# Widths of the busy products around the first product of the condition network

## The diff under test

The busy products ahead of the first product go from four of 512 columns to two of 512 and one of 128. Those behind it go from 512 and 256 columns to 512 and 128. The later calls of `keep_busy` stay.

```diff
             pe.wait_ge(s_busy, 1)
-            keep_busy(TW, TW, TW, TW)
+            keep_busy(TW, TW, P)
             pe.wait_ge(s_first, 16)
             nc.tensor.matmul(ps[:, HB, 0:B], cond[:, C_W0:C_W0 + HID], cond[:, C_EMB:C_EMB + B],
                              start=True, stop=True).then_inc(s_cmm, 1)
-            keep_busy(TW, HW)
+            keep_busy(TW, P)
             pe.wait_ge(s_cond, 16)
             pe.wait_ge(s_cact, 1)
             nc.tensor.matmul(ps[:, HB, 64:64 + B], cond[:, C_W1:C_W1 + HID], h1[:, :],
```

## The computation

```python
h = gelu(embedding @ W0 + b0)          # (32,128) @ (128,128)
h = gelu(h @ W1 + b1)
att = softmax(h @ W2 + b2)             # (32, 8)
agg_w = einsum('bk,koi->boi', att, weight)
agg_b = att @ bias_k
c = einsum('boi,bih->boh', agg_w, x) + agg_b[:, :, None]   # x: (32, 64, 1024)
t = c.reshape(2048, 1024)[:, perm].reshape(2048, 16, 64)
t = gelu(einsum('bhd,hdm->bhm', t, up))                    # m = 256
t = einsum('bhm,hmd->bhd', t, down).reshape(2048, 1024)[:, argsort(perm)]
out = x + t.reshape(32, 64, 1024)
```

## Where the time went without the edit

| what | us |
|---|---|
| median of 3 runs (lowest to highest) | 152.87 (152.83 to 152.87) |
| the profiled execution's own time | 152.87 |
| its span in the trace | 151.1 |
| TensorE matmul busy | 145.5 (96%) |
| VectorE busy | 79.5 (53%) |
| ScalarE busy | 70.2 (46%) |
| GpSimd busy | 62.6 (41%) |
| TensorE's share of the chain that ended last | 95% |

### Profiler output for the unedited kernel

The page is one execution under the profiler, slowest core; times in us unless marked ns, Lnnn a source line. Parts: engine busy times, 40 slices in busy tenths (PEclk is TensorE's granted clock), DMA queues, the critical chain, the costliest instruction groups (busy, mean ns, idle before and its releaser), DMA issues.

```text
span 151.1 us, 6200 instructions
## 1 busy us (share of the span) xinstructions
PE 145.5 (96%) x2815; PEld 80.5 (53%) x2815; DVE 79.5 (53%) x130; ACT 70.2 (46%) x78; POOL 62.6 (41%) x69
## 2 busy tenths in 40 slices
PE   6999999999999999999999999999999999999990
PEld 3474555656666666676666666666643333332340
DVE  2153365665556656555776566855643344444330
ACT  3777554333555533345522553245555555555530
POOL 2713625345553343554225533022345555552242
PEclk9999999999999999999999999999999999999998
DMA  4564997445569586568988777523044454444113
GB/s 114 163 186 142 242 323 261 152 140 165 190 109 263 194 282 218 159 198 278 261 219 235 257 226 193 222 74 140 20 127 141 154 176 161 139 143 139 69 69 139
DMA packets 12153, 26.75 MB, mean 177 GB/s; under 512 B 1632, under 2 KB 6112, under 8 KB 12128
## 3 DMA queue, kind: packets, MB, share of 16 engines
q0 software_dynamic: 5632, 18.88, 40.1%
q1 hardware_dynamic: 6352, 7.48, 16.1%
q10 hardware_dynamic: 144, 0.00, 0.1%
HBM read 15.86 MB, written 10.49 MB: 174 GB/s over the span
## 4 chain that ended last, share of the span: by engine, by line
PE 95%; ACT 1%; DVE 1%; POOL 1%; issue 1%
PE ps L589 37%; PE ps L612 35%; PE ps L560 7%; PE ps L538 6%; PE ps L621 2%; PE ps L510 2%; PE ps L432 2%; ACT L291 1%; PE ps L533 1%; POOL out L264 1%; PE ps L472 0%; PE ps L456 0%; PE ps L484 0%; ACT expd L291 0%; DVE busy L321 0%
## 5 line engine op out<-in xcount | busy, mean ns | idle before, releaser
L316 ACT ACTIVATE hid<-ps 128x1024 f32<-128x1024 f32 x64 | 62.1, 1021 | 70.1 <-PE ps L589 70.1
L589 PE MATMUL ps<-t,up_w 64*64 64x512 f32 x512 | 62.5, 590 | 0.0
L612 PE MATMUL ps<-hid,dn 64*64 64x512 f32 x480 | 61.0, 594 | 0.0
L264 POOL DMA_INDIRECT out<-g,idx x32 | 31.1, 971 | 69.0 <-DVE g L401 66.7
L401 DVE TENSOR_TENSOR g<-ps,g 128x512 f32<-128x512 f32 x60 | 41.3, 689 | 30.3 <-PE ps L612 29.9
L589 PEld LDWEIGHTS ps<-t,up_w 64*64 64x64 f32 x512 | 21.8, 134 | 19.2 <-issue 19.1
L612 PEld LDWEIGHTS ps<-hid,dn 64*64 64x64 f32 x480 | 18.6, 134 | 16.8 <-issue 8.0
L359 DVE COPY xp<-ps 128x512 f32<-128x512 f32 x22 | 15.2, 692 | 20.8 <-PE ps L538 20.2
L560 PEld LDWEIGHTS ps<-mix_w,xp 64*64 64x64 f32 x768 | 18.6, 134 | 9.6 <-issue 7.1
L538 PEld LDWEIGHTS ps<-cond,g 64*64 64x64 f32 x672 | 16.6, 134 | 9.0 <-issue 9.0
L373 DVE TENSOR_TENSOR t<-ps,mix_b 128x512 f32<-128x512 f32 x24 | 16.4, 683 | 3.7 <-PE ps L560 3.7
(11 more groups left out here) (49 smaller groups left out, 27.4 us busy)
## 6 DMA issues: line engine op xcount, KB each, us to landing
x_nat<-xn SPq DMA_DIRECT2D x4, 512.0 KB, 4.9
t_dram<-t_nat SPq DMA_DIRECT2D x8, 256.0 KB, 4.8
mix_b<-bias_dram SPq DMA_DIRECT2D x3, 256.0 KB, 5.3
up_w<-up_l SPq DMA_DIRECT2D x1, 512.0 KB, 6.0
dn<-down_l SPq DMA_DIRECT2D x1, 512.0 KB
out<-g,idx POOLq DMA_INDIRECT x32
up_w<-up_l SPq DMA_DIRECT2D x2, 128.0 KB, 2.4
dn<-down_l SPq DMA_DIRECT2D x2, 128.0 KB, 3.6
```

The costliest lines, as they stand in the source:

```text
L264: pool.indirect_dma_start(out=out, out_offset=bass.IndirectOffsetOnAxis(ap=idx[:, c, q:q + 1], axis=0), in_=g[:, c, q, :], in_offset=None) ...
L316: nc.scalar.activation(hid[:, r % 2, c, :, :], ps[:, HB + 2 * c:HB + 2 * c + 2, :], ACT.Gelu).then_inc(s_gelu, 1)
L589: last = nc.tensor.matmul(ps[half(j), HB + 2 * n + e, :], up_w[half(e), c, n * P + j * DH:n * P + (j + 1) * DH], t[half(e), r % T_RING, :] ...
L612: last = nc.tensor.matmul(ps[half(e), YB + i, :], dn[half(i), c, e, n, :], hid[half(i), r % 2, n, e, :], start=(n == 0), stop=(n == MC - 1))
```

## Timing with the edit

Slower: a run takes 0.75% more time than it did.

| | before | after |
|---|---|---|
| median, us (22 executions each) | 152.87 | 154.33 |
| lowest to highest | 152.82 to 154.15 | 152.65 to 155.00 |
| executions under 153.6 | 21 | 5 |
| the profiled execution's own time | 152.87 | 154.81 |
| its span in the trace | 151.1 | 153.0 |

The ratio after to before is 1.0075, 95% interval 1.0056 to 1.0094. The profile is of an execution of the upper group.

What follows compares the result with a forecast made beforehand. The prediction took the condition network's serial chain, then TensorE's stream, as the bound. An earlier first product (0.25) and narrower products behind it (0.07) gave 0.32 us off 152.87: 152.55 us, range 152.2 to 153.0.

Steps and rivals of the forecast that it cites:

- What bounds the kernel: Until about 7.3 us the condition network's serial chain, then TensorE's stream; an earlier network start should move the end by as much.
- The first product 0.25 us earlier: Network start: fewer busy columns stream until about 2.42 us, weights land at 2.72, first product ends near 3.36, 0.25 earlier.
- The rest of the chain keeps its lengths: Chain behind the first two products: lengths unchanged, so the gains of 0.25 and 0.07 us reach the end.
- 1.2 columns per ns: Busy products' streaming rate at the clock's lower level, read from a later row of 2304 columns in 1.92 us.
- The narrower products behind it, 0.07 us: Between first and second product: 128 columns less save 0.11 us at most, of which 0.07 was taken.
- I take the clock to rise where it did: TensorE's clock: its rise to the higher level stays at about 7 us despite less activity ahead.
- The rival: Clock rises one stretch later; transposes and aggregation from 7.3 us run at half speed, costing about 1.3 us; slower chance 0.20.

## Looking back

### Why the prediction was wrong

The prediction was 152.55 us, a gain of 0.32, from a first product 0.25 us earlier, 0.07 from the narrower products behind it, and a clock that rises where it did. The measured median is 154.33 us against 152.87.

- **What bounds the kernel: right.** It was said that TensorE's stream follows the condition network and that a shift ahead of it reaches the end whole. The first up product came 1.91 us later in the profiled execution (13.86 us in place of 11.95), and its span is 1.9 us longer.
- **The first product 0.25 us earlier: right; that all of it reaches the end: not shown.** It was forecast to end near 3.36 us, bound by the landing of its weights; it ended at 3.36 and had ended at 3.61. "The rest of the chain keeps its lengths" did not hold in full. In the late execution that was profiled, the weight-spreading product waited for the busy products behind the third product (they end at 7.21 us) and no longer for the softmax, and started 0.13 to 0.20 us earlier. In the five early executions of the changed kernel the gain is 0.17 us from lowest to lowest (152.82 to 152.65) and 0.10 from median to median (152.87 to 152.77); none of them was profiled. The forecast also read 1.2 columns per ns from 2304 columns in 1.92 us, a row in which the clock already rises; wholly at the lower level the record of the same columns reads 2.10 us. That the reading came out right is luck; the figure itself is right, since 512 columns took 0.43 us from one weight load to the next.
- **The narrower products behind it, 0.07 us: worth nothing.** The second product waits for the first Gelu and not for them: with those behind narrowed alone its weight load began at 4.05 us, as before. From the end of the first product to the end of the second it is 1.08 us with either width. The kernel with this narrowing alone took 152.91 us, a ratio of 1.0015 (0.9994 to 1.0036).
- **"I take the clock to rise where it did": this step failed, and it decides the outcome.** Main cause: with two busy products of 512 columns and one of 128 ahead of the first product, in place of four of 512, TensorE's clock stays at its lower level (1.2 GHz) past the network in most executions, 17 of 22. In the profiled one it rose at 13.08 us in place of 6.96, and nearly everything from the weight-spreading product to the first up product ran at that level: 6.65 us (7.21 to 13.86) in place of 4.61 (7.34 to 11.95). The network's start takes back 0.13 of these 2.04.

The fewer busy products ahead of the first product, with those behind it as before, gave 154.32 us. Over all kernels that were run, the columns ahead of the first product sort the executions into early (under 153.6 us) and late. The columns behind are those up to the second product; the last column is the rise of the clock in the one execution of each kernel that was profiled, and that execution's time:

| kernel | columns ahead, behind | early | rise, us (time, us) |
|---|---|---|---|
| before, in all comparisons | 2048, 768 | 64 of 68 | 6.96 (152.87) |
| only those behind narrower | 2048, 640 | 9 of 11 | 11.33 (154.22) |
| as many ahead, begun 0.4 us earlier | 2048, 768 | 10 of 12 | 12.78 (154.94) |
| three of 512 ahead | 1536, 768 | 4 of 12 | 12.51 (154.55) |
| 512, 512, 128 ahead: the changed kernel | 1152, 640 | 5 of 22 | 13.08 (154.81) |
| the same, those behind as before | 1152, 768 | 0 of 5 | 12.14 (154.39) |
| the same, another 512 behind | 1152, 1280 | 0 of 4 | 11.48 (154.31) |
| the same, first product held back | 1152, 768 | 3 of 12 | 8.00 (153.30) |

In the two executions with a rise at 6.96 and 8.00 us the time is under 153.6, in the six with a rise from 11.33 us on it is above, and but for the kernel with 0.2 us more outside its span (154.94 us) a later rise goes with a longer time throughout. The other executions are told early or late by their time alone.

Neither the gap ahead of the first product (three of 512 leave none) nor the network's place in time (held back by 0.25 us it is still mostly late, moved forward by 0.2 us it is mostly early) explains this alone; what is left is the streaming that was taken from the first microseconds. Whether the columns ahead of the first product count by themselves, or all of them up to the second, is not shown: the kernel with another 512 behind still has 384 fewer in all than before, and ran four times. With 1536 and with 1152 columns ahead the shares (4 of 12, 5 of 22) cannot be told apart.

That the rise varies is what the Trainium skill, "TensorE: Matmul & The Clock Gate", Part 1, leads one to expect: it has the lower level as the default, lifted by activity, at a point that varies by half a microsecond either way from run to run, since the hardware's watching does not start anew with the kernel. The rows here agree that it varies, but by far more: 6.96 to 13.08 us over eight traces of eight kernels that differ only in their start, and the times of the changed kernel alone fall into two groups 1.1 us apart (152.96 and 154.06 at the edges). No run here shows when the hardware's watching begins.

The rival was named with 0.20 for its chance and 153.9 us for its time. Both were too small. The late profiled execution took 154.81, since the rise came six microseconds later, so that the lower level reached over the 4.61 us up to the first up product and not only over the 3.1 that the rival counted; this cost 2.04 us and not 1.3. The evidence was thin where it mattered: the forecast took a single trace of the kernel before and three executions, all of the early kind, as a fixed property of the kernel. One of its own 22 executions was already late (154.15 us), and four of 68 over all comparisons, which a sample of three did not show.

### What to carry to other kernels

Filler products that nobody reads can still be what buys the clock for the real work behind them, so price a cut in them by what the next microseconds would cost at the lower level: here 0.10 to 0.17 us won in the early executions, and 1.2 to 2.1 us lost in the 17 late ones of 22. Look at the list of executions and not at the median alone; two groups 1.1 us apart, in one and the same kernel, say that the order of the program does not fix the time alone, and a change can act on the shares of the groups. Read the clock from the duration of one matmul shape in both traces (222 ns against 312 for 64 columns in f32) whenever a kernel's first microseconds are changed.

### What was not expected of the hardware

The same program can get the higher clock level at times that differ by microseconds between executions: with only the products behind the first one narrowed, most executions match the kernel before, whose profiled clock rose at 6.96 us, and one at 154.22 us had its rise at 11.33 us. More streaming behind the first product (1280 columns in place of 640) repaired nothing in four executions, while the change, 896 columns fewer ahead of it and 128 fewer behind, turned 21 early executions of 22 into 5. And the granted clock in the table of stretches read 1.00 throughout, from the start of the span on, in the changed kernel also where 2304 columns took 2.10 us and every duration shows the lower level; it counts what stands ahead of the first recorded change as full. Open stays why the kernel with as much streaming, begun earlier, took 0.2 us more outside its span, which ate the gain of its early executions.
